# The first token group of the second FFN between batches 5 and 6 of the second attention

## The edit

Slots -1 to 5 of the attention now serve batches 0 to 5 alone. Then group 0 of the second FFN runs. Inside its units 3 to 6 stand the scores and maxima of batches 6 and 7 (`SCORES_AFTER`), and their queries are made in slots 4 and 5. Behind group 0 the turned scores, exponentials and value products of batches 6 and 7 follow one after the other, with the transposes of group 0's mixed values between them; then come groups 1 to 3. The output projections of batches 4 and 5 go into group 0, those of 6 and 7 into group 1, the shared and mixed down products of group 0 behind the first unit of group 1. The norms of the last two batches' tokens, which VectorE did ahead of and in slots -1 and 0, are spread over slots -1 to 2, and GpSimd takes the Newton steps of two inverse roots. `bV` and `bM` hold the late scores in turn, and the exponentials of batch 6 get another place. The diff, cut to its core:

```diff
@@ -254,6 +256,8 @@
 
         def e16(b, i, j):
 
+            if b == EARLY:
+                return e_even[i // 2][:, i % 2, j]
             return e_odd[i // 2][:, i % 2, j] if b % 2 else hT[:, i, j]
 
         ors = sb("ors", [P, NT, H1])
@@ -526,17 +530,19 @@
                     move_values(1)
                 turn_maxima(2 * g)
                 turn_maxima(2 * g + 1)
-            turn_tokens(B - 2)
-            turn_tokens(B - 1)
-            for b in range(B):
-                if b == 1:
-                    turn_queries(B - 2)
-                    turn_queries(B - 1)
+            for b in range(EARLY):
+                if b == 2:
+                    turn_tokens(EARLY)
+                    turn_tokens(EARLY + 1)
                 if b == 4:
-                    turn_maxima(B - 2)
+                    turn_queries(EARLY)
                 turn_out(b)
                 if b == 4:
-                    turn_maxima(B - 1)
+                    turn_queries(EARLY + 1)
+            for b in range(EARLY, B):
+                turn_maxima(b)
+            for b in range(EARLY, B):
+                turn_out(b)
             for c in range(NG):
 
                 sp.wait_ge(s["m_upd"], (c + 1) * TG + 1)
@@ -556,12 +562,15 @@
 
             return LOW_OF.count(LOW_OF[i]) * b + LOW_RANK[i] + 1
 
-        EARLY = B - 2
+
+        def query_bank(b):
+            return TOKENS_0[b % 2] if b < EARLY else bM
 
         def score_bank(b, u):
-            return TOKENS_0[u % 2] if b < EARLY else bM
+            return TOKENS_0[u % 2] if b < EARLY else [bV, bM][u % 2]
 
         U1 = 10
+        SCORES_AFTER = {3: (EARLY, 0), 4: (EARLY, 2), 5: (EARLY + 1, 0), 6: (EARLY + 1, 2)}
 
         @block.scalar
         def _(act):
...
@@ -899,20 +913,33 @@
             def group1(c, following):
                 for u in range(U1):
                     gate1(c, u)
-                    if u == 0 and c:
-                        mixed_hi(c - 1)
+                    if u == 0:
                         weights_turned(c)
+                    if c == 0 and u == 0:
+                        out_integers(EARLY - 1)
+                    if c == 1 and u == 0:
+                        out_integers(B - 1)
                     if u in (1, 2):
                         shared_hi(c, u - 1)
-                    if u == 2 and c == 0:
-                        weights_turned(c)
+                    if u == 1 and c >= 2:
+                        mixed_hi(c - 1)
                     if u == 4 and following:
                         next_tokens_hi(c + 1)
-                    if u == 7 and following:
+                    if u == (7 if c else 9) and following:
                         router_exp(c + 1)
 
             router_exp(0)
-            for c in range(0, NG - 1):
+            group1(0, True)
+            for i in range(4):
+                exp1(EARLY, i)
+            for i in range(4):
+                exp1_hi(EARLY, i)
+                exp1(EARLY + 1, i)
+            mixed_hi(0)
+            for i in range(4):
+                exp1_hi(EARLY + 1, i)
+            out_integers(EARLY)
+            for c in range(1, NG - 1):
                 group1(c, True)
             group1(NG - 1, False)
             mixed_hi(NG - 1)
...
@@ -1508,47 +1532,36 @@
                 dve.wait_ge(s["fx_hi"], NG * KC + k + 1)
                 dve.tensor_tensor(gxT[:, 1, k], bM[:, :], gxT[:, 0, k], ALU.subtract).then_inc(s["fx_lo"], 1)
 
-            token_stats(NG - 1)
-            for slot in range(-1, B):
+            for slot in range(-1, EARLY):
                 b = slot + 1
-                if slot == 2:
-                    queries1_lo(EARLY)
+                if slot == 5:
                     queries1_lo(EARLY + 1)
-                if slot == 5:
-                    score_max(EARLY, 3)
-                    split_max(EARLY)
-                if slot == B - 1:
-                    first_tokens_lo(1)
+                    first_tokens_lo(0)
                 if slot >= 1:
                     out_norms(slot - 1)
-                if slot == 0:
-                    token_values()
+                if slot == 5:
+                    first_tokens_lo(1)
                 if slot == 4:
-                    score_max(EARLY, 0)
-                if slot == 5:
-                    for u in range(3):
-                        score_max(EARLY + 1, u)
-                    out_update(slot - 2)
-                    score_max(EARLY + 1, 3)
-                    split_max(EARLY + 1)
-                    group_norms()
+                    dve.wait_ge(s["ln_ready"], LN_BATCHES + 1)
                     group_scales(0)
-                if slot == 6:
-                    first_tokens_lo(0)
-                if b < B:
+                if b < EARLY:
                     exp1_lo(b, 1)
                 if slot == -1:
+                    token_stats(NG - 1)
+                if slot == 0:
                     token_norms(NG - 1)
-                if slot == 4:
-                    score_max(EARLY, 1)
-                if slot == -1:
+                if slot == 1:
                     token_rounds()
-                if slot >= 2 and slot != 5:
+                if slot >= 2:
                     out_update(slot - 2)
-                if slot == 4:
-                    score_max(EARLY, 2)
+                if slot == 2:
+                    token_values()
+                if slot == 3:
                     dve.wait_ge(s["a_upd"], TG // NT)
                     group_stats(0)
+                    guess(grstd[:, :], gvar[:, :]).then_inc(s["ln_guess"], 1)
+                if slot == 4:
+                    queries1_lo(EARLY)
             restart()
 
             dve.sem_inc(s["m_h"], 2)
@@ -1588,6 +1601,8 @@
             def hidden1(c, u):
                 dve.wait_ge(s["m_silu"], c * U1 + u + 1)
                 dve.wait_ge(s["m_u"], c * U1 + u + 1)
+                if c == 1 and u < 2:
+                    dve.wait_ge(s[LOW_OF[2 + u]], low_count(B - 1, 2 + u))
                 if u in (2, 3):
                     dve.wait_ge(s["m_lo"], c * 2 + u - 1)
                 dve.scalar_tensor_tensor(out=hh32[:, u % 2, :], in0=[bPa, bPb][u % 2][:, :], scalar=HS / WS,
@@ -1651,43 +1666,58 @@
                     if u in (1, 2):
                         shared_lo(c, u - 1)
                     if u == 0 and following:
-                        dve.wait_ge(s["a_upd"], min((c + 2) * TG // NT, B - 2 if c == 0 else B))
+                        dve.wait_ge(s["a_upd"], (c + 2) * TG // NT if c != 1 else EARLY)
                         group_stats(c + 1)
                         guess(grstd[:, :], gvar[:, :]).then_inc(s["ln_guess"], 1)
-                    if u == 0 and c:
+                    if u == 2 and c >= 2:
                         mixed_lo(c - 1)
-                    if u == 1 and c == 0:
-                        out_update(B - 1)
+                    if c == 0 and u in (2, 4):
+                        out_update(EARLY - 3 + u // 2)
+                    if c == 1 and u in (2, 3):
+                        out_update(EARLY + u - 2)
                     if u == 2:
                         router_mixture(c)
-                    if u == 3 and c:
+                    if u == (4 if c > 1 else 1) and c:
                         update1(c - 1)
                     if u > 2 and u % 2 == 0:
                         mixed_sum(u - 1)
                     if u >= 2:
                         mix1(c, u)
+                    if c == 0 and u in SCORES_AFTER:
+                        b, two = SCORES_AFTER[u]
+                        score_max(b, two)
+                        score_max(b, two + 1)
+                        if two:
+                            split_max(b)
                     if following:
-                        if u == 3:
-                            dve.wait_ge(s["ln_ready"], LN_BATCHES + c + 1)
+                        if u == 2:
+                            dve.wait_ge(s["ln_ready"], LN_BATCHES + c + 2)
                             group_scales(c + 1)
                         if u == 5:
                             next_tokens_lo(c + 1)
                         if u == 6:
                             router_max(c + 1)
-                        if u == 8:
+                        if u == 7 and c:
                             router_top(c + 1)
-                        if u == 9:
+                        if u == 8 and c:
                             router_chosen(c + 1)
                 mixed_sum(U1 - 1)
                 restart()
 
             step(dve.memset(rex[:, :, E1:E1 + SENTINELS], -1.0))
             router_max(0)
-            out_norms(B - 1)
-            out_update(B - 2)
+            out_norms(EARLY - 1)
             router_top(0)
             router_chosen(0)
-            for c in range(0, NG - 1):
+            group1(0, True)
+            exp1_lo(EARLY, 1)
+            router_top(1)
+            mixed_lo(0)
+            exp1_lo(EARLY + 1, 1)
+            router_chosen(1)
+            out_norms(EARLY)
+            out_norms(EARLY + 1)
```

(163 more changed lines are left out.)

21 lines of the change are left out of this document (10 added, 11 removed).

## What the kernel has to compute

```python
def _L1_xattn_ref(x, cond, wq, bq, wkv, bkv, wp, bp):   # 16 heads of 16 values, 64 keys for each batch
    q = _qdq(x) @ _qdq(wq).T + bq                       # _qdq: int8 rounding by the largest absolute value
    kv = cond @ wkv.T + bkv
...
    attn = jax.nn.softmax(jnp.einsum('bnhd,bmhd->bhnm', q, k) * scale, axis=-1)
    o = jnp.einsum('bhnm,bmhd->bnhd', attn, v).reshape(B, N, C)
    out = _qdq(o) @ _qdq(wp).T + bp
    return out

def _L1_ffn_ref(x, w_router, w_gate, w_up, w_down, amplitudes, expert_scale, shared_...):
    probs = jax.nn.softmax(xt @ w_router, axis=-1)      # 128 experts, the best 4 are taken
    topk_p, topk_idx = jax.lax.top_k(probs, TOPK)
...
    basis = jax.nn.silu(gate) * up                      # 8 bases of 128 values
    mixed = jnp.einsum('tek,tki->tei', mix_sel, basis)
    down = jnp.einsum('tei,ih->teh', mixed, w_down)
...
    shared = jax.nn.silu(xt @ shared_w_gate) * (xt @ shared_w_up) @ shared_w_down

x = x + jnp.tanh(g_xattn[1]) * _L1_xattn_ref(_layernorm(x, axis=-1), ctx_2048, ...)
x = x + jnp.tanh(g_ffn[1]) * _L1_ffn_ref(_layernorm(x, axis=-1), ...)
```

## The kernel as it stood

| | |
|---|---|
| time, median of 3 runs | 1164.63 us (1162.78 to 1167.25) |
| profiled execution, time / span | 1165.4 us / 1163.6 us |
| granted TensorE clock, mean | 0.93 |
| TensorE (PE) busy | 1015.1 us (87%) |
| VectorE (DVE) busy | 863.8 us (74%) |
| ScalarE (ACT) busy | 606.9 us (52%) |
| GpSimd (POOL) busy | 376.1 us (32%) |

### Its profile

How to read it: one execution, slowest core, us unless ns; L and a number is a source line. 1 busy time by engine, 2 the same in 40 slices (tenths; PEclk the granted TensorE clock), 3 DMA queues, 4 the chain that set the end, 5 groups by cost and what they waited for, 6 DMA issues and landing times.

```text
span 1163.6 us, 21550 instructions
## 1 busy us (share of the span) xinstructions
PE 1015.1 (87%) x7628; PEld 712.9 (61%) x7628; DVE 863.8 (74%) x2088; ACT 606.9 (52%) x1406; POOL 376.1 (32%) x672
## 2 busy tenths in 40 slices
PE   3777999999999999978459899999999778787987
PEld 2456878787878788867335565666655344444543
DVE  3668998989898988887734876675746777667555
ACT  2357878787878778878533433232334534233231
POOL 1547465655646374532100022031041432000000
PEclk9689999999999999999979999999999567899888
DMA  7145776565665657567633004003120300000000
GB/s 271 26 122 121 141 170 138 104 132 104 122 125 111 128 103 144 92 127 183 80 77 146 1 1 91 6 19 49 12 55 6 60 18 16 5 1 19 19 1 37
DMA packets 234640, 92.47 MB, mean 79 GB/s; under 512 B 193442, under 2 KB 227364, under 8 KB 233764
## 3 DMA queue, kind: packets, MB, share of 16 engines
q1 hardware_dynamic: 232084, 83.74, 34.5%
q10 hardware_dynamic: 2448, 7.35, 2.5%
HBM read 20.79 MB, written 2.10 MB: 20 GB/s over the span
## 4 chain that ended last, share of the span: by engine, by line
PE 58%; DVE 21%; ACT 8%; issue 7%; DMA 3%; POOL 1%; ACTq 1%; DVEq 0%; POOLq 0%
PE bV L1968 5%; PE pS L311 4%; PE pS L312 4%; PE pS L313 4%; PE pP L311 3%; PE pP L312 3%; PE pP L313 3%; PE bQ L1952 3%; DVE pk L1070 3%; PE bM L311 2%; PE bM L312 2%; PE bM L313 2%; ACT pk L631 2%; PE bR L311 2%; PE bR L313 2%
## 5 line engine op out<-in xcount | busy, mean ns | idle before, releaser
L631 ACT ACTIVATE pk<-p,einvp 128x192 f16<-128x192 f32 (+1 forms) x256 | 109.1, 496 | 74.9 <-DVE einvp L1049 74.9
L1968 PE MATMUL bV<-raw,va 128*128 128x256 f16 x832 | 103.8, 277 | 23.5 <-DMA raw<-pk 16.0
L782 ACT ACTIVATE e<-pS 128x512 f32<-128x512 f32 x64 | 38.1, 596 | 159.2 <-PE pS L313 159.2
L1743 POOL TENSOR_TENSOR qh<-qa,qh 128x512 f16<-128x512 f32 x64 | 74.1, 1158 | 129.6 <-ACT qh L603 129.5
L1070 DVE SCALAR_TENSOR_TENSOR pk<-p,einvp,pk 128x192 f16<-128x192 f32 (+1 forms) x256 | 106.7, 478 | 10.4 <-ACT pk L631 8.8
L1399 DVE SCALAR_TENSOR_TENSOR e<-pP,e 128x512 f32<-128x512 f32 x64 | 44.1, 690 | 89.7 <-PE pP L313 65.4
L1968 PEld LDWEIGHTS bV<-raw,va 128*128 128x128 f16 x832 | 82.0, 99 | 36.2 <-DMA raw<-pk 16.3
L311 PE MATMUL bQ<-xT,parts 128*128 128x256 f16 x244 | 69.8, 286 | 19.6 <-DVE rv L1023 12.1
L1747 POOL TENSOR_TENSOR qa<-qa,qs 128x512 f32<-128x512 f32 x64 | 81.2, 1269 | 0.3
L1952 PEld LDWEIGHTS bQ<-hsel,sq 128*128 128x128 f32 x488 | 62.6, 196 | 25.5 <-DVE qs L1041 22.2
L1952 PE MATMUL bQ<-hsel,sq 128*128 128x2 f32 x488 | 62.9, 251 | 11.9 <-DVE qs L1041 11.2
(11 more groups left out here) (564 smaller groups left out, 3339.7 us busy)
## 6 DMA issues: line engine op xcount, KB each, us to landing
raw<-qh SPq DMA_DIRECT2D x256, 64.0 KB, 2.1
va<-va SPq DMA_DIRECT2D x40, 128.0 KB, 2.9
va<-vC SPq DMA_DIRECT2D x24, 128.0 KB, 3.1
raw<-in_w_q SPq DMA_DIRECT2D x2, 1024.0 KB, 13.6
raw<-in_w_kv SPq DMA_DIRECT2D x2, 1024.0 KB, 13.8
raw<-in_w_o SPq DMA_DIRECT2D x1, 2048.0 KB, 8.3
raw<-in_w_g ACTq DMA_DIRECT2D x1, 2048.0 KB, 9.3
raw<-in_w_u ACTq DMA_DIRECT2D x1, 2048.0 KB, 8.4
```

Source lines behind the costliest of these rows:

```text
L631: last = act.activation(pk[:, n % 2, hh, HI_AT[t]:HI_AT[t] + SPAN[t]], p[:, n % 2, hh, AT[t]:AT[t] + SPAN[t]], ACT.Copy, scale=einvp[:, n ...
L782: act.activation(sg[:, u % 2, :], bS[u % 2][:, :], ACT.Silu, scale=1.0 / WS)\
L1743: pool.tensor_tensor(qh[:, m % 2, 1], qa[:, m % 2], qh[:, m % 2, 0], ALU.subtract).then_inc(s["q_lo"], 1)
L1968: last = pe.matmul(bV[:, t * 2 * P:(t + 1) * 2 * P], va[:, b % 2, of, cols], pT[:, r, :, turned, :], start=(k == 0), stop=(k == len(terms) ...
```

## Measured

Change in run time: -1.4%.

| | median | runs | ratio to before |
|---|---|---|---|
| before | 1165.94 us | 4 (1162.78 to 1169.05) | |
| after the change | 1149.43 us | 4 (1147.45 to 1153.83) | 0.9864 (0.9823 to 0.9905) |

The account below looks back on a forecast made before the run. The prediction took the second attention to be short of parallel work rather than bound by one engine, with idle time ending mostly on VectorE. Its terms, -8 - 7 - 5 + 5 + 3 = -12 us, gave 1153 us, range 1140 to 1166.

Parts of the forecast that it names:

- -8 us (start of the attention): Second attention's start: spreading the last tokens' norms removes the 4.8 us wait and part of VectorE's head, 8 us gained.
- -7 us (maxima): Attention slots: the eight score maxima (5.5 us) move into FFN units where VectorE has free time, 7 us gained.
- -5 us (batches 6 and 7: 21 us taken out, 16 us put behind group 0): Batches 6 and 7, 21 us in the attention, stand alone behind the first FFN group for about 16 us, saving 5 us.
- +5 us (group 0): First group of the second FFN: TensorE's added scores, waits on the maxima and a later router result cost 5 us.
- +3 us (group 1): Second group of the second FFN: it waits 3 us for two output norms on VectorE.
- the 15 us for removed waits: Second attention: the gains of 8 us from its start and 7 us from the maxima.
- The waits named: TensorE's idle time in the second attention: 8.4 us on a score maximum, 4.8 us on the last group's transposed tokens.
- The rival: Behind batches 6 and 7 alone, the clock halves: 20 us gain lost, 8 us costs stay, about 1172 us; slower had 0.16.

## Review

### Why the prediction was right in its number and wrong in its sum

The main cause of the 16.5 us is an order of work that the prediction did not weigh at all: at the boundaries of the second FFN's groups VectorE was late for TensorE. The change also moves TensorE's transposes of a group's mixed values one unit later, and VectorE's choice of experts and scaling of the next tokens one unit earlier. This order alone, put into the kernel before, took 1132.0 us (ratio 0.9728, 0.9663 to 0.9792). The changed kernel with only this order undone took 1161.3 us (ratio 0.999, 0.996 to 1.0021).

**How the boundary works.** TensorE wanted the mixed values of a group as soon as the next group's first unit was issued, and the router's chosen experts right behind them. These are VectorE's instructions during TensorE's 3.73 us wait, from 1072.49 us, in the kernel before (start, length, engine and line):

```profile
1072.31 0.69 DVE L1593 SCALAR_TENSOR_TENSOR e<-pP,e 128x512 f32<-128x512 f32 x1 [0.27 <-DVE top L1573]
...
1074.96 0.28 DVE L1579 MATCH_REPLACE8 raw<-top,raw 128x132 f32<-128x132 f32 x1
1075.28 0.69 DVE L1581 TENSOR_TENSOR raw<-raw 128x512 f32<-128x512 f32 x1
1075.88 0.28 DVE L1621 TENSOR_TENSOR parts<-parts,qq 128x128 f32<-128x128 f32 x1
```

and TensorE's transposes of the mixed values and, behind them, of the chosen experts:

```profile
1076.22 1.11 PE L2276 MATMUL bQ<-ident,parts 128*128 128x128 f32 x4 [3.73 <-DVE parts L1621]
1077.13 1.06 PE L2302 MATMUL bR<-ident,raw 128*128 128x128 f32 x4
```

The wait has two parts. Until 1074.10 us VectorE does the product (L1593) and mixing of unit 9, which the last sum of the mixed values (L1621) needs: TensorE asked a unit too early. From 1074.10 to 1075.88 us it chooses the experts (L1579, L1581), which the sum does not need: the sum takes 0.28 us and waited its turn for 1.8 us. The Trainium skill, PSUM — Partial Sum Buffer, section "Engine vs sequencer instructions", states that the queues of ScalarE, VectorE and GpSimdE are strict FIFO; the trace agrees, as the sum's last input was written at 1074.2 us and the sum started at 1075.88 us. A second wait, 2.25 us, stood at the next tokens, whose scaling came behind the update of x.

The group between its two token transposes adds up: 34.14 us without a wait (boundary order alone in the kernel before), 40.14 us with the waits but with TensorE kept busy by idle matmuls (granted clock 1.00), 42.89 us before (0.92). So 6.0 us are waits (3.7 + 2.3) and 2.75 us are the lower clock behind them; the changed kernel takes 34.15 us. VectorE was busy for 27.57 of the 42.89 us: it had time enough, and only the order of the work on the two engines made it late. Moving the transposes later without the router gained 13.6 us, and a 3.5 us wait on the chosen experts came in place of the first one, since they stood as late as the sum; moving the router and scaling earlier without the transposes gained 16.7 us and left 2.1 us of wait, unit 9's own work. Both together gained 31 us and left no wait in this group.

**Point by point.** The prediction summed -8 us (start of the attention), -7 us (maxima), -5 us (batches 6 and 7: 21 us taken out, 16 us put behind group 0), +5 us (group 0) and +3 us (group 1) to -12 us.

- The attention's slots. -8, -7 and -21 us would make them 36 us shorter; they became 23.2 us shorter (96.66 to 73.47 us), or 20.0 us against the shortest of five traces with the code of before (93.45 us). The two slots of batches 6 and 7 make up some 21 us of that, so next to nothing came of the 15 us for removed waits. The waits named did go: that on maxima fell from 8.4 us to 0.8 us, that on the last tokens' transposes from 4.8 us to none. But the slots go on at the same pace, 10.7 us each over nine before (10.4 us in the shortest trace) and 10.5 us each over seven after. The step that failed is that a wait taken away is time won. TensorE waited instead 8.3 us on output norms and 10.1 us on a transposed output, whose DMA stood behind those of the last tokens. With the last tokens' DMAs issued one output later the 10.1 us wait was gone too, and the stage took 73.45 us against 73.47 us, at a lower clock (0.56 against 0.63). Which chain sets the pace stays open.
- Batches 6 and 7 behind group 0. Predicted 16 us; between the last silu of group 0 and the first of group 1 lie 26.2 us, where 2.5 us lay before, so they cost 23.7 us. They run one after the other: the second batch's exponentials write the buffer that the first batch's low parts on GpSimd still read, and its value products wait 6.9 us for the first batch's output norms. The clock there was 0.69.
- Group 0. Predicted +5 us; from its first silu to its last it takes 38.3 us against 36.1 us, +2.2 us, with a wait of 5.2 us on the router's chosen experts where before it waited 4.0 us for its first hidden unit. The maxima (5.4 us) fit into VectorE's free time, as forecast. Group 1's first units: +3 us predicted, -0.6 us measured.
- All of this together: -12 us predicted, +2.0 us measured in the two traces, and no difference in whole runs: with this part and the old boundary order the kernel took 1161.3 us, beside 1163.28 us before.
- The FFN's boundaries behind group 1's tokens: 0 us predicted, -16.7 us measured (111.7 to 95.0 us from group 2's tokens to the end). The prediction read a group at 42.9 us with VectorE 15 us free and took it as settled, and its list of waits ended at 1010 us. The same list over the rest of the span names 13.1 and 6.5 us of waits on VectorE.
- The rival, a lower clock behind batches 6 and 7 that loses all of the gain (1172 us), did not come: the clock was 0.69 in that stretch, but 0.98 in group 1's first units.

So the number fell into the range by luck: the foreseen gain of the attention's new order did not come, and one that nobody had foreseen was about as large. The part of the change in its title is a loss beside the boundary order: with the boundary order alone the kernel is 17 us faster than with both, since batches 6 and 7 stand where the boundary of groups 0 and 1 gains 10.8 us, and they cost all that the slots give back.

### What to carry to other kernels

Read a long diff for what it moves in passing, and read TensorE's waits over every stage that the diff touches, not only over that in its title. An engine that is free for a third of a stage can still be late for TensorE: ask of each wait what stood ahead of the releasing instruction on its engine, whether the waiting engine needed that first, and whether it could ask later. Before counting a removed wait as time won, find what paces the stage; where the time for each step stays the same, another wait takes its place.

### What the runs showed of the hardware

- **Idle time costs twice, but not each time.** In the changed kernel with the old boundary order TensorE waited 3.50 us at two boundaries for the same line. Behind the first the granted clock stayed at 1.00 (the higher level, 2.4 GHz), behind the second it was 0.56, close to the lower one:

```profile
1076.60:1080.10 3.50, 0.02 (x1) 0.00 (x0) 3.43 (x16) 0.00 (x0) 0.00 (x0) 1.00 0.00 0
1080.10:1086.90 6.80, 6.78 (x40) 4.15 (x41) 4.47 (x14) 3.16 (x6) 2.87 (x12) 1.00 0.01 1
...
1116.50:1120.00 3.50, 0.01 (x1) 0.00 (x0) 3.43 (x16) 0.00 (x0) 0.00 (x0) 0.90 0.00 0
1120.00:1126.90 6.90, 6.90 (x25) 3.94 (x25) 1.36 (x3) 2.31 (x4) 0.00 (x0) 0.56 0.01 2
```

- **The two levels show in the starts of matmuls.** Those of 512 columns start 0.43 us apart behind the wait in the kernel before (1077.98, 1078.41, 1078.84 us) and 0.21 to 0.22 us apart at clock 1.00 in the kernel with extra matmuls in the waits (1074.65, 1074.86, 1075.08 us). The Trainium skill, TensorE: Matmul & The Clock Gate, section "Wait — 56ns, not 53.3ns?", gives 426.7 and 215.7 ns for them; the trace agrees.
- **VectorE is slower while GpSimd works.** The four scalings of the last tokens took 1.37 us before, with GpSimd idle, and 4.69 us after the change, where three of GpSimd's subtractions ran from 907.01 us for 3.47 us and a fourth right behind them:

```profile
907.01 3.47 POOL L1872 TENSOR_TENSOR parts<-e,parts 128x512 f16<-128x512 f32 x3
907.10 4.69 DVE L1364 TENSOR_SCALAR axn<-x,amv,arstd 128x256 f32<-128x256 f32 x4 [2.92 <-POOL arstd L1742]
```

  The kernel before shows the same within 3.5 us, on one small instruction three times, the second of them during two subtractions of GpSimd:

```profile
897.18 0.16 DVE L945 TENSOR_TENSOR awork<-awork,arstd 128x4 f32<-128x4 f32 x1
897.75 2.27 POOL L1842 TENSOR_TENSOR hT<-e,hT 128x512 f16<-128x512 f32 x2 [1.03 <-ACT hT L825]
897.77 1.15 DVE L945 TENSOR_TENSOR awork<-awork,arstd 128x4 f32<-128x4 f32 x1
900.26 0.16 DVE L945 TENSOR_TENSOR awork<-awork,arstd 128x4 f32<-128x4 f32 x1
```

  No run here moved these alone, so the overlap is seen and the cause is argued. The Trainium skill, GPSIMD Engine Reference, section "Specifications", lists GpSimd's SBUF interfaces as shared with VectorE, with contention against VectorE's instructions that have two SBUF inputs or use a two-port mode. The trace agrees for the small instruction, which has two SBUF inputs.
